# Softmax sums turned in square blocks on VectorE, output projection per quad of heads and behind the last values

### Which function is being tuned?

```python
def _L0_gnn_ref(h_target, h_neigh, adjacency, edge_types, Wq, bq, Wk, bk, Wv, bv, Wo, bo, E):
    msg = h_neigh[None, :, :] + E[edge_types]
    q = (h_target @ Wq.T + bq).reshape(Bt, H, DH)
    k = (msg @ Wk.T + bk).reshape(Bt, Bn, H, DH)
    v = (msg @ Wv.T + bv).reshape(Bt, Bn, H, DH)
    scores = jnp.einsum('bhd,bnhd->bhn', q, k) / np.sqrt(DH).astype(np.float32)
    mask = adjacency[:, None, :] == 0
    scores = jnp.where(mask, jnp.float32(-1000000000.0), scores)
    attn = jax.nn.softmax(scores, axis=-1)
    attn = jnp.where(mask, jnp.float32(0.0), attn)
    out = jnp.einsum('bhn,bnhd->bhd', attn, v).reshape(Bt, d)
    return out @ Wo.T + bo
x = _layernorm(x + _L0_gnn_ref(x, ..., adj, adj, ...), axis=-1)
```

### Which lines change?

The sums no longer go through TensorE to be turned. VectorE's `transpose` turns each square block of 32 by 32 where it stands, and a strip has 32 rows: macros 0 to 4 together from their copies in SBUF, macros 5, 6 and 7 one by one straight from PSUM. The small number that keeps a denominator from zero was a bias of the copy; for macros 5 to 7 a matmul of one row (`guard_row` by `one_row`) now puts it into the PSUM bank first. The normalised blocks are turned back by VectorE too, in three groups (macros 0 to 4, 5 and 6, 7), with their padding, so that Wo is laid out in strips of 32 rows per quad and a tile's projection is two matmuls instead of one. All projections and residuals stand behind the last `values`. The order of VectorE's work changes with it, one mask (macro 5, head 2) moves from GpSimd to VectorE, some PSUM banks change hands, and Wo, now twice as wide, is loaded on its own on the sync engine's queue. `turn_o`, `turn_back`, `residual` on TensorE and `copy_back` on ScalarE and VectorE are gone.

```diff
+GROUPS = [range(0, 5), range(5, 7), range(7, 8)]
+COPIED = GROUPS[0].stop
 HEADS = [2, 3, 0, 1]
-POOL_HEADS = [[3, 1], [3, 0], [2, 3], [2, 3], [2, 3], [2, 3, 1], [2, 3], [2]]
-DVE_HEADS = [[], [1], [1], [1], [1], [], [0, 1], [0]]
+POOL_HEADS = [[3, 1], [3, 0], [2, 3], [2, 3], [2, 3], [3, 1], [2, 3], [2]]
+DVE_HEADS = [[], [1], [1], [1], [1], [2], [0, 1], [0]]
...
         probs = sb("probs", [P, MACROS, QUAD, NT, P])
-        o_sb = sb("o_sb", [P, MACROS, P])
+        guard_row = sb("guard_row", [1, P], BF16)
+        one_row = sb("one_row", [1, P], BF16)
+        o_sb = sb("o_sb", [P, COPIED, P])
+        o_turn = sb("o_turn", [P, MACROS, QUAD, STRIP])
         r_denom = sb("r_denom", [P, MACROS, QUAD])
-        o_norm = sb("o_norm", [P, BT // P, H, DH])
-        o_back = sb("o_back", [P, BT // P, P])
+        o_norm = sb("o_norm", [P, MACROS, QUAD, STRIP])
+        o_back = sb("o_back", [P, MACROS, P])
         stats = sb("stats", [P, BT // P, 6])
...
         def peaks_place(m):
-            return {0: ps_s[0], 1: slot(2), LASTM: slot(LASTM)}[m][:, 0:P]
+            return {0: ps_s[0], 1: slot(2), LASTM: score_bank(LASTM, 0)}[m][:, 0:P]
         def sum_of(m):
-            return (slot(m + 3) if m < 4 else [bank_of(LASTM, 1), ps_s[3], ps_s[0], ps_s[1]][m - 4])[:, 0:P]
-        turn_bank = [slot(LASTM), ps_u[0], ps_u[3]]
-        back_bank = [slot(LASTM), slot(LASTM), ps_s[3]]
-        out_bank = [ps_u[1], ps_s[0], ps_s[2]]
+            return (slot(m + 3) if m < 4 else slot(LASTM) if m == 4 else [ps_s[3], ps_s[0], ps_s[1]][m - COPIED])[:, 0:P]
+        out_bank = [slot(LASTM), ps_s[2], ps_u[3]]
...
             load_adj(3)
+            sp.dma_start(vin_sb[:, D:3 * D], vin[:, D:3 * D]).then_inc(wo_in, 16)
...
             nc.gpsimd.memset(v_ones[:, :, :, DH:STRIP], 1.0).then_inc(ones_ready, 1)
+            nc.gpsimd.memset(guard_row[:].rearrange("p (g j) -> p g j", g=QUAD)[:, :, 0:DH], 0.0).then_inc(guard_row_ready, 1)
+            nc.gpsimd.memset(guard_row[:].rearrange("p (g j) -> p g j", g=QUAD)[:, :, DH:STRIP], TINY
+                             ).then_inc(guard_row_ready, 1)
+            nc.gpsimd.memset(one_row[:], 1.0).then_inc(guard_row_ready, 1)
+            nc.gpsimd.memset(o_norm[:, :, :, DH:STRIP], 0.0).then_inc(pads_ready, 1)
...
                 nc.scalar.activation(o_sb[:, m, :], sum_of(m), ACT.Identity, bias=guard[:]).then_inc(o_copied[m], 1)
-            def copy_back(part):
-                tiles = PARTS[part]
-                act.wait_ge(back_turned, part + 1)
-                nc.scalar.activation(o_back[:, tiles.start:tiles.stop, :],
-                                     back_bank[part][:, 0:P * len(tiles)].rearrange("p (i b) -> p i b", b=P),
-                                     ACT.Copy).then_inc(back_ready[part], 1)
...
             deviation(0)
-            copy_o(LASTM)
             act.wait_ge(rstd_ready, 1)
...
                                      scale=rstd[:, i, :]).then_inc(y_ready[0], 1)
-            copy_back(1)
-            copy_back(2)
             deviation(1)
...
-            def normalise(part):
-                tiles = PARTS[part]
-                ms = slice(2 * tiles.start, 2 * tiles.stop)
-                n = ms.stop - ms.start
-                dve.wait_ge(o_turned, part + 1)
-                turned = turn_bank[part][:, 0:P * n].rearrange("p (m g j) -> p m g j", m=n, g=QUAD)
-                nc.vector.reciprocal(r_denom[:, ms, :], turned[:, :, :, DH]).then_inc(inverted, 1)
-                dve.wait_ge(inverted, part + 1)
-                out_ = o_norm[:, tiles.start:tiles.stop, :, :].rearrange("p i (q g) d -> p (i q) g d", q=2)
-                nc.vector.tensor_tensor(out_, turned[:, :, :, 0:DH],
-                                        r_denom[:, ms, :].rearrange("p m (g o) -> p m g o", o=1)
+            def turn_o(ms, sums):
+                nc.vector.transpose(o_turn[:, ms.start:ms.stop, :, :].rearrange("p m b j -> p (m b j)"),
+                                    sums).then_inc(o_turned, 1)
+            def turn_copied():
+                for m in GROUPS[0]:
+                    dve.wait_ge(o_copied[m], 1)
+                turn_o(GROUPS[0], o_sb[:].rearrange("p m b -> p (m b)"))
+            def turn_summed(m):
+                dve.wait_ge(summed, m + 1)
+                turn_o(range(m, m + 1), sum_of(m))
+            def normalise(group):
+                ms = slice(GROUPS[group].start, GROUPS[group].stop)
+                dve.wait_ge(o_turned, max(1, ms.stop - COPIED + 1))
+                nc.vector.reciprocal(r_denom[:, ms, :], o_turn[:, ms, :, DH]).then_inc(inverted, 1)
+                dve.wait_ge(inverted, group + 1)
+                dve.wait_ge(pads_ready, 1)
+                out_ = o_norm[:, ms, :, 0:DH].rearrange("p m b j -> p (m b) j")
+                nc.vector.tensor_tensor(out_, o_turn[:, ms, :, 0:DH].rearrange("p m b j -> p (m b) j"),
+                                        r_denom[:, ms, :].rearrange("p m (b o) -> p (m b) o", o=1)
                                                          .broadcast_to(list(out_.shape)),
...
-            def copy_o(m):
-                dve.wait_ge(guard_ready, QUAD)
-                dve.wait_ge(summed, m + 1)
-                nc.vector.tensor_scalar(o_sb[:, m, :], sum_of(m), guard[:], None, ALU.add).then_inc(o_copied[m], 1)
-            def copy_back(part):
-                tiles = PARTS[part]
-                dve.wait_ge(back_turned, part + 1)
-                nc.vector.tensor_copy(o_back[:, tiles.start:tiles.stop, :],
-                                      back_bank[part][:, 0:P * len(tiles)].rearrange("p (i b) -> p i b", b=P)
-                                      ).then_inc(back_ready[part], 1)
+            def turn_back(group):
+                ms = slice(GROUPS[group].start, GROUPS[group].stop)
+                dve.wait_ge(o_ready, group + 1)
+                nc.vector.transpose(o_back[:, ms, :].rearrange("p m b -> p (m b)"),
+                                    o_norm[:, ms, :, :].rearrange("p m b j -> p (m b j)")).then_inc(back_ready, 1)
...
             unit_max(2, [3])
-            for p in range(3, MACROS):
+            for p in range(3, LASTM):
                 unit_max(p, range(QUAD))
-                if p == LASTM:
-                    normalise(0)
-                    add_peaks(LASTM)
                 for g in DVE_HEADS[p - 2]:
                     mask_probs(p - 2, g)
+            unit_max(LASTM, [0, 1])
+            for g in DVE_HEADS[LASTM - 2]:
+                mask_probs(LASTM - 2, g)
+            unit_max(LASTM, [2, 3])
+            turn_copied()
+            add_peaks(LASTM)
+            normalise(0)
             for g in DVE_HEADS[LASTM - 1]:
                 mask_probs(LASTM - 1, g)
-            copy_o(5)
-            copy_back(0)
+            turn_back(0)
             for g in DVE_HEADS[LASTM]:
                 mask_probs(LASTM, g)
-            copy_o(6)
+            turn_summed(5)
+            turn_summed(6)
+            normalise(1)
+            turn_back(1)
+            turn_summed(LASTM)
+            normalise(2)
+            turn_back(2)
             moments(0)
...
                                            ALU.mult).then_inc(off_ready, 1)
-            normalise(1)
-            normalise(2)
             moments(1)
...
                     pe.wait_ge(unit_maxed[0], 3)
-                if m == LASTM:
-                    pe.wait_ge(o_ready, 1)
                 for g in range(QUAD):
...
                             pe.wait_ge(unit_maxed[u], MACROS)
-                        if g == 1:
-                            pe.wait_ge(o_copied[4], 1)
+                        if g == 0:
+                            pe.wait_ge(shifted, len(TURNED))
                 elif m and g in DVE_HEADS[m - 1]:
...
                 elif m == 4:
-                    pe.wait_ge(unit_maxed[1], MACROS)
+                    pe.wait_ge(unit_maxed[0], MACROS)
                 elif m == 5:
                     exp_done(LASTM - 1, 3)
+                else:
+                    pe.wait_ge(dve_masked, done_by(DVE_HEADS, LASTM - 1))
+                if m >= COPIED:
+                    pe.wait_ge(guard_row_ready, 3)
+                    nc.tensor.matmul(sum_of(m), guard_row[:], one_row[:], start=True, stop=False, skip_group_check=True)
                 pe.wait_ge(exped, QUAD * (m + 1))
...
                         last = nc.tensor.matmul(sum_of(m)[strip(g), :], v_ones[:, t, QUAD * q + g, :],
-                                                probs[:, m, g, t, :], start=(t == 0), stop=(t == NT - 1))
+                                                probs[:, m, g, t, :], start=(t == 0 and m < COPIED),
+                                                stop=(t == NT - 1), skip_group_check=True)
                 last.then_inc(summed, 1)
-            def turn_o(part):
+            def project(part):
+                pe.wait_ge(xb_ready, 1)
+                pe.wait_ge(wo_in, 16)
                 if part == 0:
```

(72 more changed lines are left out.)

### What does the profiler show before the change?

One profiled execution on the slowest core, in us unless ns is written; L12 is line 12 of the kernel. 1 busy time (PEld: TensorE's weight loads), 2 busy tenths in 40 slices (PEclk: granted clock), 3 DMA queues, 4 the chain that ended last, 5 costly groups with the idle time before them and its releaser, 6 DMA issues.

```text
span 48.7 us, 1777 instructions
## 1 busy us (share of the span) xinstructions
PE 43.7 (90%) x684; PEld 32.7 (67%) x684; DVE 33.5 (69%) x116; ACT 31.6 (65%) x64; POOL 24.7 (51%) x27
## 2 busy tenths in 40 slices
PE   0999999999999999999999999999999999989100
PEld 0338859555868498699699697797858778847000
DVE  2604168979706998969989959999812994692930
ACT  0009635832444998969959949959459999484400
POOL 4800000069037495896966947939999991000000
PEclk9999999999999999999999999999999999999975
DMA  0499998996000011110010110110000000002111
GB/s 0 84 360 288 337 376 175 270 386 243 15 13 0 0 7 1 1 1 14 0 1 0 1 8 13 1 1 13 0 0 0 13 0 0 0 0 64 43 54 54
DMA packets 6231, 3.46 MB, mean 71 GB/s; under 512 B 3152, under 2 KB 5840, under 8 KB 6224
## 3 DMA queue, kind: packets, MB, share of 16 engines
q1 hardware_dynamic: 5360, 2.50, 19.0%
q10 hardware_dynamic: 864, 0.85, 6.4%
HBM read 3.08 MB, written 0.26 MB: 69 GB/s over the span
## 4 chain that ended last, share of the span: by engine, by line
PE 85%; DVE 7%; ACT 1%; issue 1%
PE ps_s L607 22%; PE ps_u L534 16%; PE ps_u L627 11%; PE ps_s L531 5%; PE ps_s L528 5%; PE ps_u L525 5%; PE ps_s L627 4%; PE ps_s L591 4%; PE ps_s L720 2%; DVE y_sb L483 2%; DVE stats L471 2%; PE ps_u L563 2%; PE ps_u L653 1%; PE ps_u L658 1%; PE ps_u L641 1%
## 5 line engine op out<-in xcount | busy, mean ns | idle before, releaser
L420 DVE CUSTOM_DVE_ANT_0 masked<-ps_u,mask_max 128x512 bf16<-128x512 f32 x32 | 20.4, 687 | 4.3 <-issue 2.0
L262 POOL TENSOR_TENSOR probs<-probs,adj_t_sb 128x512 int32<-128x512 int32 x16 | 20.0, 1273 | 4.9 <-ACT probs L296 4.9
L534 PE MATMUL ps_u<-k_sb,q_sb 32*128 32x512 f32 (+1 forms) x80 | 16.2, 532 | 0.0
L296 ACT ACTIVATE probs<-ps_s 128x512 f32<-128x512 f32 x23 | 12.2, 598 | 4.0 <-PE ps_s L607 3.9
L607 PE MATMUL ps_s<-q_sb,k_sb 32*128 32x128 f32 x160 | 9.9, 281 | 0.0
L607 PEld LDWEIGHTS ps_s<-q_sb,k_sb 32*128 32x128 f32 x160 | 8.7, 186 | 0.2 <-issue 0.2
L534 PEld LDWEIGHTS ps_u<-k_sb,q_sb 32*128 32x128 f32 x80 | 5.9, 184 | 2.8 <-issue 2.1
L246 POOL TENSOR_SCALAR mask_t<-adj_t_sb 128x512 bf16<-128x512 int32 x1 | 1.9, 1928 | 7.9 <-DMA adj_t_sb<-adj_t 7.9
L627 PE MATMUL ps_u<-probs,v_ones 128*32 128x128 f32 x160 | 5.4, 276 | 0.0
L607 PE MATMUL ps_s<-qs,k_sb 32*128 32x128 f32 x72 | 5.2, 279 | 0.0
L607 PEld LDWEIGHTS ps_s<-qs,k_sb 32*128 32x128 f32 x72 | 4.6, 186 | 0.4 <-DVE qs L432 0.4
(11 more groups left out here) (89 smaller groups left out, 54.8 us busy)
## 6 DMA issues: line engine op xcount, KB each, us to landing
adj_t_sb<-adj_t SPq DMA_DIRECT2D x2, 512.0 KB, 8.6
adj_sb<-adj SPq DMA_DIRECT2D x3, 256.0 KB, 8.2
q_sb<-peak SPq DMA_DIRECT2D x20, 0.5 KB, 2.0
kin_sb<-kin ACTq DMA_DIRECT2D x1, 194.0 KB, 2.9
qin_sb<-qin ACTq DMA_DIRECT2D x1, 192.0 KB, 5.5
qin_sb<-qin SPq DMA_DIRECT2D x1, 129.5 KB, 2.7
kin_sb<-kin SPq DMA_DIRECT2D x1, 128.0 KB, 3.1
kin_sb<-kin ACTq DMA_DIRECT2D x1, 128.0 KB, 3.3
```

The lines of the kernel that those rows point to most:

```text
L262: nc.gpsimd.tensor_tensor(p, p, adj_t_sb[:, :, tile(m // 2)], ALU.mult).then_inc(pool_masked, 1)
L296: nc.scalar.activation(to, s, ACT.Exp, scale=SCALE).then_inc(exped, 1)
L420: nc.vector.tensor_tensor_reduce(masked[:, g, :], bank_of(m, g)[:], mask_max[:, m // 2, :], 1.0, FLOOR, ALU.add, ALU.max, to).then_inc(uni ...
L534: return nc.tensor.matmul(bank_of(m, g)[:, cols], q_sb[strip(g), m % 2, tile(m // 2)], k_sb[strip(g), m % 2, cols], start=True, stop=True)
```

### How fast was the old version?

| what | value |
|---|---|
| time, median of 3 runs (50.74 to 52.28) | 51.04 us |
| the profiled execution's own time | 50.5 us |
| its span | 48.7 us |
| TensorE matmul busy (PE) | 43.7 us, 90% |
| TensorE weight load busy (PEld) | 32.7 us, 67% |
| VectorE busy (DVE) | 33.5 us, 69% |
| ScalarE busy (ACT) | 31.6 us, 65% |
| GpSimd busy (POOL) | 24.7 us, 51% |
| mean granted TensorE clock | 0.982 |
| chain that ended last | PE 85%, DVE 7%, ACT 1% |

### Faster or slower?

New time over old: 1.008, so slower.

The changed kernel is slightly slower: 51.34 us (median of 20 runs, 50.76 to 53.07) against 50.97 us (20 runs, 50.27 to 52.76), a ratio of 1.008 with a 95% interval of 1.004 to 1.0119. A later set of runs beside the kernel before gave 1.0132 (1.0068 to 1.0196). The forecast was 50.5 us, about 1% faster. Some executions of every kernel are disturbed and up to 2 us longer; the ratios leave them out, the medians do not.

What follows compares the result with a forecast made beforehand. The end was taken to hang on a chain alternating between TensorE and VectorE: 1.45 us gained before the last values, about 0.95 us given back, so about 0.5 us less; predicted 50.5 us, range 49.6 to 51.3.

Steps and rivals of the forecast that it cites:

- the gain of 1.45 us ahead of the last values: End chain: last mask ends about 0.45 us earlier; last values start about 39.9 us instead of 41.36 us.
- VectorE's last mask was to end about 0.45 us earlier: VectorE ahead of the last values: 640-wide turn ends and shift starts about 35.9 us, so this mask ends 0.45 us earlier.
- Taking four turns (0.66 us) off TensorE: TensorE before the values of macro 4: without these 128-wide turns, macro 6's last scores end about 0.4 us earlier.
- exponentials would then hold the scores of macro 6: TensorE at macro 6: its last scores end about 0.4 us earlier, then limited by waiting for exponentials.
- give back 0.95 us: Behind the last values: first projection with six matmuls, not four, and VectorE's sums, normalisations and back turns cost about 0.95 us.
- The 640-wide turn: VectorE ahead of the shift of the last queries: estimated 0.8 us, from 0.68 us for 512 elements, ending about 35.9 us.
- the way to a slower end that the prediction named: VectorE square-block turns at twice the estimate: some 2,050 columns add over 2 us, about 52.1 us; chance of slower 0.14.

### Why was the prediction wrong?

**Main cause.** The multiply that normalises macros 0 to 4 stood blocked behind a running GpSimd mask. The change moved an operand: the sums were read from PSUM before and come from SBUF now, where the reciprocals already were. It took 1.33 us instead of about 0.5 us. With the 20 reciprocals in PSUM and nothing else changed it took 0.49 us, and the kernel 50.63 us, a ratio to the kernel before of 0.9928 (0.9885 to 0.9971), where the changed kernel as it is had 1.008 (1.004 to 1.0119) and, measured again beside other runs, 1.0132 (1.0068 to 1.0196). With GpSimd's mask given to TensorE instead, the multiply, both operands in SBUF, took 0.49 us as well, at a ratio of 0.999 (0.9956 to 1.0024).

The traces agree once each is counted from its own first values (macro 0, the first product of exponentials and v), where the executions are already late by different amounts. All times in us:

| | first values start | shift, after them | last values, after them | last result ends, after them |
|---|---|---|---|---|
| kernel before | 19.20 | 17.18 | 22.16 | 27.54 |
| forecast, from the start of the kernel before | | 16.7 | 20.7 | 27.0 |
| changed kernel | 19.30 | 17.14 | 21.66 | 27.99 |
| changed kernel, measured again | 19.81 | 16.89 | 21.41 | 27.74 |
| changed, reciprocals in PSUM | 19.56 | 16.88 | 20.99 | 27.33 |
| changed, GpSimd's mask on TensorE | 19.44 | 16.92 | 21.03 | 27.36 |

The shift is the instruction that folds the maxima of the last macro into its queries. By these traces the change is faster without the block, by 0.21 or 0.18 us, and slower with it, by 0.45 or 0.20 us.

**The step that failed** is the gain of 1.45 us ahead of the last values: VectorE's last mask was to end about 0.45 us earlier, so that the last values, no longer behind a projection, could start at about 39.9 us instead of 41.36 us. The prediction priced VectorE's turns but had no term for the multiply in front of the masks. What the trace of the changed kernel shows: the two masks of macro 6 start only as the multiply ends, at 38.21 us, 0.63 us later than before; the values of macro 6 wait for them; and the turn back of 0.83 us, meant for the idle time ahead of the last mask, runs until 40.2 us, in front of it. The last mask ended at 40.81 us instead of the forecast 39.89 us, and the last values started at 40.96 us: 0.40 us gained, not 1.45 us. With the reciprocals in PSUM, the block gone, they started at 40.55 us. Counted from the first values, the changed kernel measured again misses the forecast 20.7 us by 0.71 us, and 0.42 us of that is the block (21.41 against 20.99 us).

**A smaller miss in the same step.** Taking four turns (0.66 us) off TensorE ahead of the values of macro 4 was to bring the shift of the last queries from 36.38 to about 35.9 us, 0.48 us earlier. The prediction said that exponentials would then hold the scores of macro 6, and they did: TensorE waited 0.43 us for them in the first trace of the changed kernel, where the shift started at 36.44 us. Counted from the first values, the shift came 0.26 to 0.30 us earlier in the three other traces of the table and only 0.04 us earlier in the first, in which one transfer of row maxima took 3.5 us to land; in those three the longest took 2.3 to 2.7 us. That the transfer made the difference is not shown.

**What was right.** Behind the start of the last values, the longer way through projections to the last result was forecast to give back 0.95 us, and the stretch from the start of the last values to the last result grew from 5.38 to 6.33 us, 0.95 us. Leaving out one of each tile's two projection matmuls brought the first moments 0.39 us nearer to the start of the last values, so the doubled projection does lie on the path. The 640-wide turn took 0.84 us for an estimate of 0.8 us; the way to a slower end that the prediction named, turns at twice their price, did not happen. Putting the first projection back ahead of the last values brought the moments 1.37 us earlier and the last values 1.33 us later, and the ratio to 0.9995 (0.9955 to 1.0034): the order costs less than it moves. With that and the reciprocals in PSUM together the kernel took 50.23 us, ratio 0.9859 (0.9799 to 0.992).

**What stays open.** The change seems to start late, too. The first projection of q starts at 3.42 us in the one profile of the kernel before and at 3.61 to 3.69 us in all seven of the changed kernel and its variants. By the first values the lag is 0.10 us in one profile of the changed kernel and 0.61 us in the other. The latter execution took 51.28 us where the profiled one of the kernel before took 50.5 us: 0.61 us of the 0.78 us was there before the first values, and 0.20 us came behind them. Whether the change does that to the first loads, or whether it is scatter, was not tried. It also blurs what the block is worth. From the first values on, the traces give 0.41 us (27.74 against 27.33 us) or 0.66 us (27.99 against 27.33 us); the ratios of 1.008 and 0.9928 differ by 0.015, about 0.77 us, and their intervals allow 0.35 us and more.

### What carries over to other kernels?

When a change moves an operand from PSUM to SBUF, list every VectorE instruction that then reads two tensors from SBUF, and look for GpSimd's instructions that read SBUF over the same stretch: a small multiply can be charged the rest of a mask of 1.27 us. If it stands ahead of work that others wait for, leave one operand in PSUM (here in 20 free columns of a bank), or let it start before GpSimd does. And price every instruction that changes its operands, not only those that are new. Before two traces are compared by their clock times, count both from an early point that they share.

### What did the runs show of the hardware?

VectorE and GpSimd kept each other waiting where both read two tensors from SBUF, and it cost both: a multiply of 0.49 us took 1.33 to 1.34 us behind a running GpSimd mask, in four traces, and GpSimd's next mask, started under the multiply's end, took 1.53 us instead of 1.27 us. Begun 0.24 us ahead of GpSimd, the same multiply took its 0.49 us and the mask 1.39 us, 0.11 us more than the next one. Each of the three waits is 0.12 to 0.15 us shorter than what was left of the other's instruction (0.84 of 0.99 us, 0.26 of 0.38 us, 0.11 of 0.25 us). VectorE's masks, which read one operand from SBUF and one from PSUM, and its turns, which read one, showed no such wait beside GpSimd (0.64 us each for the two masks of macro 6, 0.83 and 0.84 us for the 640-wide turns). The Trainium skill (SBUF — State Buffer, "Who interferes with whom") has this as an exclusive lock on a port that the two engines share, taken in order of issue; these numbers agree with it on who waits in both orders, and within 0.15 us on how long.

VectorE's square-block turns of 32-bit data took 0.31 us for 128 columns, 0.45 us for 256 and 0.83 us for 640 from SBUF: about 1 ns a column on top of about 0.2 us. The Trainium skill (Vector Engine (DVE) Microarchitecture Reference, "3.8 The reshape front-end and per-opcode configuration") says that a transpose is pipelined to sustain one element per cycle per lane. The even slope fits a steady rate of that kind; the length of VectorE's cycle was not measured here.
